# Two attention layers and a mixture of experts on one core: a new order of the second stage's steps, other orders of waits, and no unread products

**Trace summary.** How to read it: one execution, slowest core, us unless ns; L and a number is a source line. 1 busy time by engine, 2 the same in 40 slices (tenths; PEclk the granted TensorE clock), 3 DMA queues, 4 the chain that set the end, 5 groups by cost and what they waited for, 6 DMA issues and landing times.

```text
span 625.7 us, 13718 instructions
## 1 busy us (share of the span) xinstructions
PE 598.9 (96%) x4724; PEld 391.7 (63%) x4724; DVE 482.1 (77%) x1797; ACT 403.1 (64%) x690; POOL 316.7 (51%) x382
## 2 busy tenths in 40 slices
PE   7999998999999999999999999999999999999895
PEld 3576644445456676666666666666666656667785
DVE  2857879868678888977999798889888988853555
ACT  3564737455557686777677767686777666775653
POOL 7140252412333666455837474557555665665763
PEclk9999979589779998999999999999999999999998
DMA  8701004202400240034003400340133000000000
GB/s 301 252 3 35 1 3 158 47 3 103 104 2 2 104 104 1 2 121 104 4 2 120 104 1 3 136 89 1 46 117 63 3 19 3 3 3 18 1 18 18
DMA packets 25271, 34.69 MB, mean 55 GB/s; under 512 B 7849, under 2 KB 14450, under 8 KB 24946
## 3 DMA queue, kind: packets, MB, share of 16 engines
q1 hardware_dynamic: 24450, 33.80, 18.7%
q10 hardware_dynamic: 752, 0.01, 0.1%
HBM read 20.17 MB, written 13.11 MB: 53 GB/s over the span
## 4 chain that ended last, share of the span: by engine, by line
PE 73%; DVE 11%; ACT 3%; issue 3%; SPq 1%; POOL 1%; DMA 0%; DVEq 0%; ACTq 0%; POOLq 0%
PE turn L1197 18%; PE turn L1189 14%; PE psV L1253 11%; PE psS L1223 7%; PE psW L1241 7%; DVE psS L1475 4%; PE turn L1159 3%; PE turn L1139 2%; PE turn L1082 2%; PE turn L1170 1%; PE turn L1074 1%; DVE late L1540 1%; PE turn L1181 1%; PE turn L1142 1%; PE turn L1126 1%
## 5 line engine op out<-in xcount | busy, mean ns | idle before, releaser
L1475 DVE CUSTOM_DVE_ANT_0 psS<-psS,maskb 128x128 f32<-128x128 f32 (+1 forms) x498 | 232.1, 517 | 43.0 <-PE psS L1223 41.4
L1382 ACT ACTIVATE prob<-psW 128x1024 f32<-128x1024 f32 (+1 forms) x192 | 182.7, 952 | 79.3 <-PE psW L1241 78.7
L1036 POOL TENSOR_SCALAR_AFFINE_SELECT prob<-prob 128x512 f32<-128x512 f32 x128 | 80.1, 635 | 164.1 <-ACT prob L1382 163.3
L1197 PE MATMUL turn<-wexp,late 128*128 128x128 f32 x1016 | 129.9, 282 | 1.9 <-DVE late L1540 1.3
L1197 PEld LDWEIGHTS turn<-wexp,late 128*128 128x128 f32 x1016 | 119.8, 193 | 12.3 <-issue 6.3
L1540 DVE SCALAR_TENSOR_TENSOR late<-late,turn 128x512 f32<-128x512 f32 x128 | 87.0, 682 | 40.5 <-ACT late L1339 38.0
L1223 PE MATMUL psS<-kT,qT 24*128 24x256 f32 (+1 forms) x498 | 110.8, 415 | 5.5 <-DVE top L1475 3.7
L1339 ACT ACTIVATE late<-turn 128x512 f32<-128x512 f32 x128 | 76.5, 600 | 41.2 <-PE turn L1189 37.7
L1241 PE MATMUL psW<-qT,kT 26*128 26x256 f32 (+2 forms) x512 | 97.0, 411 | 3.3 <-ACT prob L1382 2.6
L1253 PE MATMUL psV<-prob,va 128*32 128x512 f32 (+3 forms) x1024 | 93.8, 463 | 0.0
L1051 POOL TENSOR_TENSOR late<-late 128x512 f32<-128x512 f32 x62 | 79.1, 1276 | 4.9
(11 more groups left out here) (283 smaller groups left out, 776.7 us busy)
## 6 DMA issues: line engine op xcount, KB each, us to landing
kT<-stackk SPq DMA_DIRECT2D x28, 192.0 KB
qT<-stackq SPq DMA_DIRECT2D x28, 192.0 KB
qT<-shiftT SPq DMA_DIRECT2D x256, 2.0 KB
stackk<-ks SPq DMA_DIRECT2D x7, 512.0 KB, 3.2
stackq<-qs SPq DMA_DIRECT2D x7, 512.0 KB, 4.2
prob<-in_xT SPq DMA_DIRECT2D x4, 512.0 KB, 6.4
X<-in_x SPq DMA_DIRECT2D x1, 2048.0 KB, 15.9
out<-late SPq DMA_DIRECT2D x8, 256.0 KB, 2.4
```

The costliest lines, as they stand in the source:

```text
L1036: pool.affine_select(out=blk, in_=blk, compare_op=ALU.is_ge, fill=0.0, base=0, pattern=[[0, 4], [1, P]], channel_multiplier=-1).then_inc(s ...
L1197: last = mm(into[:, D * c:D * c + D], hid[:, n % 2, k, P * c:P * c + P], wexp2[:, n, k, :], start=(k == 0), stop=(k == 1))
L1382: A(into, src, ACT.Exp).then_inc(s["exp_ready"], 1)
L1475: last = V.tensor_tensor_reduce(at, at, maskb[:, T - P * (c + 1):T], 1.0, BIG, ALU.add, ALU.max, top[:, u % 2, c, 2 * p + j:2 * p + j + 1])
```

**Old kernel.**

| what | value |
| --- | --- |
| median of 3 runs | 628.9 us (627.12 to 630.53) |
| span of the profiled execution | 625.7 us |
| TensorE matmul busy | 598.9 us (96%), 4724 instructions |
| VectorE busy | 482.1 us (77%), 1797 instructions |
| ScalarE busy | 403.1 us (64%), 690 instructions |
| GpSimd busy | 316.7 us (51%), 382 instructions |
| chain that ended last | PE 73%, DVE 11%, ACT 3%, issue 3% |

**Task.**

```python
def layer(x):                                   # x: (8, 512, 128)
    x = layernorm(x + gated_attention(x))       # first stage: 16 heads of 64, a gate keeps 32 tokens of a sequence
    x = x + causal_mla(rmsnorm(x, g1))          # second stage: 16 heads of 8, keys and values from a latent of 64
    x = x + experts(rmsnorm(x, g2))
    return layernorm(x)

def causal_mla(h):
    q, c = h @ Wq, h @ Wdkv
    k, v = c @ Wuk, c @ Wuv
    a = softmax(where(causal, q @ k.T / sqrt(8), -1e9))      # per head
    return (a @ v) @ Wo

def experts(h):                                 # every token runs all 8 experts, two get a weight
    top_v, top_i = top_k(h @ gate_w, 2)
    combine = scatter(softmax(top_v), top_i)
    hid = silu(einsum("td,edh->teh", h, w1))    # 8 experts, 256 hidden
    ye = einsum("teh,ehd->ted", hid, w2)
    return einsum("te,ted->td", combine, ye)
```

**Patch.** Nearly every number in the tables of places is another, so that the steps of the second stage interleave in another order on each engine; the amount of work is the same but for the 57 unread products, which are gone. For seven kinds of step TensorE now waits for the bank last and for its operand first; ScalarE waits for the product first in `hidden` and `sum`, and GpSimd for the bank's reader first in `add`. ScalarE's `weight` no longer waits for the value products of the group before; an assertion on the order of the places stands in its stead. The tables left out below change in the same way as those shown.

```diff
@@ -608,154 +608,161 @@
 
 AHEAD = 10
 WEIGHT_AT = [
-    0.021, -0.023, 0.172, 0.091, 0.147, 0.116,
+    0.231, 0.602, 0.481, 0.52, -0.229, 0.249,
 ]
 
 SCORE_AT = [
-    0.235, 0.285, 0.164, 0.086, 0.012, 0.113,
+    0.391, 0.471, -0.196, 0.27, 0.152, 0.069,
 ]
 
 MAXIMUM_AT = [
-    0.19, 0.195, 0.078, 0.31, 0.048, 0.568,
+    0.428, 0.26, -0.205, 0.249, 0.565, 1.255,
 ]
...
 UNIT_AT = [
-    14.615, 14.909, 15.962, 16.872, 17.392, 17.868, 20.157, 20.546, 21.905, 22.696, 23.886, 24.349, 25.857,
-    26.285, 28.022, 28.855, 29.343, 29.779, 31.595, 32.474, 33.025, 34.234, 35.443, 37.743,
+    13.867, 14.775, 15.031, 16.867, 17.871, 18.525, 20.377, 21.216, 21.41, 23.211, 23.363, 24.649, 27.011,
+    25.819, 27.855, 28.036, 29.681, 29.764, 31.756, 32.565, 33.072, 34.707, 35.365, 37.99,
 ]
...
 OF_SECOND = {
-    ("next", 0): -30.218, ("nextT", 0): -23.94, ("raw", 0): -21.191, ("raw", 1): -19.238, ("raw", 2): -18.432,
-    ("store", 0): -19.758, ("stack", 0): -17.091,
+    ("next", 0): -24.478, ("nextT", 0): -22.606, ("raw", 0): -21.531, ("raw", 1): -20.351, ("raw", 2): -18.28,
+    ("store", 0): -18.196, ("stack", 0): -17.298,
 }
 
 
...
-UNREAD_AT = [
-    -33.991, -32.16, -28.904, -19.356, -7.869, -7.51, 0.169, 3.334, 0.778, 0.967, 1.503, 8.507, 15.245, 16.842,
-    25.465, 26.856, 28.658, 35.691, 38.732, 38.748, 11.859, -1.985, 11.472, 14.597, 10.877, 59.509, 7.139,
-    9.369, 34.613, 26.457, 6.105, 0.338, -36.215, -4.344, -4.464, -4.162, 44.483, 31.13, -35.771, 3.143, 35.189,
-    59.962, 23.707, 32.019, 59.749, 28.671, 36.811, 1.384, 15.083, 23.228, 24.305, -16.8, -37.496, 3.42, 12.547,
-    3.368, -19.129,
-]
-
-
-OFFSET_EARLY = -6.602
-
-
-ROWS_FROM = -3.474
-
-ROWS_PITCH = 0.935
+UNREAD_AT = []
+
+
+OFFSET_EARLY = -3.635
+
+
+ROWS_FROM = -20.051
+
+ROWS_PITCH = 4.641
 
 
 IN_TURN = ("rest", "apply", "half parts", "half scores", "half outputs", "half delta", "turn", "attnT", "project", "tokensT", "logits", "keys", "queries", "nextT", "qkv", "raw",
            "hidden", "down")
 BANKS = 3
+OWN_WAIT_FIRST = ("turn", "attnT", "project", "tokensT", "logits", "nextT", "down")
+
+
+def values_lead_weights():
+
+    for i, (kcs, _) in enumerate(WEIGHTS):
+        for kc in kcs:
+            assert VALUE_AT[kc] < WEIGHT_STEPS + i + WEIGHT_AT[i]
+
+
+values_lead_weights()
+
 
...
@@ -1036,16 +1043,15 @@
                     pool.affine_select(out=blk, in_=blk, compare_op=ALU.is_ge, fill=0.0, base=0,
                                        pattern=[[0, 4], [1, P]], channel_multiplier=-1).then_inc(s["masked"], 1)
                 elif what == "add" and (b < B - 1 or n < NE - 2):
+                    wait_free(pool, "down", b, n)
                     if n == 0:
+                        pool.wait_ge(s["comb_ready"], b + 1)
                         pool.wait_ge(s["both_ready"], b + 1)
                     else:
                         pool.wait_ge(s["prod_used"], NE * b + n)
                     if n == NE - 1 and b + 2 < B:
 
                         pool.wait_ge(s["shift_ready"], NG * (b + 3))
-                    wait_free(pool, "down", b, n)
-                    if n == 0:
-                        pool.wait_ge(s["comb_ready"], b + 1)
                     own(pool.tensor_tensor(prod[:, n % 2, :, :], prod[:, n % 2, :, :],
                                            comb[:, :, n:n + 1].broadcast_to([P, C, D]), ALU.mult))
                     pool.tensor_tensor(acc[:, b % 2, :, :], acc[:, b % 2, :, :], prod[:, n % 2, :, :],
@@ -1058,12 +1064,17 @@
         def _(pe):
             mm, tr = nc.tensor.matmul, nc.tensor.transpose
 
+            def bank_is_left(step):
+
+                if bank_of[step][1]:
+                    pe.wait_ge(is_free(*step), bank_of[step][1])
+
             for place, step in enumerate(order):
                 what, b, n = step
                 if what in IN_TURN:
                     into = bank(*step)
-                    if bank_of[step][1]:
-                        pe.wait_ge(is_free(*step), bank_of[step][1])
+                    if what not in OWN_WAIT_FIRST:
+                        bank_is_left(step)
 
                 if what == "apply":
                     i, a = divmod(b, HB)
...
@@ -1155,28 +1167,33 @@
                 elif what == "turn":
 
                     pe.wait_ge(s["oT_sb"], NG * b + n + 1)
+                    bank_is_left(step)
                     for c in range(C):
                         last = tr(into[:, P * c:P * c + P], oT[:, n, P * c:P * c + P], ident[:, :])
                     last.then_inc(is_full(*step), 1)
                 elif what == "attnT":
-                    for g in range(NG):
+                    for g in reversed(range(NG)):
                         wait_free(pe, "turn", b, g)
+                    bank_is_left(step)
                     for c in range(C):
                         last = tr(into[:, P * c:P * c + P], attn[:, c, :], ident[:, :])
                     last.then_inc(is_full(*step), 1)
                 elif what == "project":
                     wait_free(pe, "attnT", b, 0)
+                    bank_is_left(step)
                     for c in range(C):
                         last = mm(into[:, D * c:D * c + D], attnT[:, P * c:P * c + P], wo[:, :], start=True,
                                   stop=True)
                     last.then_inc(is_full(*step), 1)
                 elif what == "tokensT":
                     pe.wait_ge(s["t_ready"], b + 1)
+                    bank_is_left(step)
                     for c in range(C):
                         last = tr(into[:, P * c:P * c + P], t[:, c, :], ident[:, :])
                     last.then_inc(is_full(*step), 1)
                 elif what == "logits":
                     wait_free(pe, "tokensT", b, 0)
+                    bank_is_left(step)
                     for c in range(C):
                         last = mm(into[:, NE * c:NE * c + NE], tT[:, P * c:P * c + P], wgate[:, :], start=True,
                                   stop=True)
@@ -1189,8 +1206,9 @@
                         last = mm(into[:, :], w[:, e, P * k:P * k + P], v[:, :], start=(i == 0), stop=(i == 2))
                     last.then_inc(is_full(*step), 1)
                 elif what == "down":
-                    for k in range(2):
+                    for k in (1, 0):
                         wait_free(pe, "hidden", b, 2 * n + k)
+                    bank_is_left(step)
 
                     for c in range(C // 2 if (b, n) == (B - 1, NE - 1) else C):
                         for k in range(2):
@@ -1332,17 +1350,17 @@
                     act.wait_ge(s["lg_shift"], b + 1)
                     A(ex[:, :, :], lgx[:, :, :], ACT.Exp).then_inc(s["lg_exp"], 1)
                 elif what == "hidden":
+                    wait_full(act, "hidden", b, n)
                     if b or n >= 2:
                         before = 2 * NE * b + n - 2
                         wait_free(act, "hidden", before // (2 * NE), before % (2 * NE))
-                    wait_full(act, "hidden", b, n)
                     A(tanh[:, n % 2, :], bank("hidden", b, n)[:, :], ACT.Tanh, scale=0.5).then_inc(s["tanh_ready"], 1)
                     if (b, n) == (B - 1, 2 * NE - 1):
 
                         A(spare3[:, :], keep["eps"][:, :], ACT.Sqrt)
                 elif what == "sum" and (b < B - 1 or n < NE - 2):
+                    wait_full(act, "down", b, n)
                     wait(act, "prod_used", NE * b + n - 1)
-                    wait_full(act, "down", b, n)
                     A(prod[:, n % 2, :, :], bank("down", b, n)[:, :].rearrange("p (c d) -> p c d", d=D),
                       ACT.Copy).then_inc(is_free("down", b, n), 1)
                 elif what == "norm root" and b == B - 1:
@@ -1371,7 +1389,6 @@
                 elif what == "weight":
                     g, i = divmod(n, WEIGHT_STEPS)
                     kcs, p = WEIGHTS[i]
-                    wait(act, "pv_done", C * (NG * b + g - 1) + kcs[-1] + 1)
                     act.wait_ge(s["st_ps"], WEIGHT_STEPS * NG * b + n + 1)
                     if len(kcs) == 2:
                         into = prob[:, kcs[0]:kcs[0] + 2, 2 * p:2 * p + 2, HALF:T].rearrange("p k j t -> p j k t")
```

More of the change, by code:

```diff
@@ L610 @@
 WEIGHT_AT = [
-    0.021, -0.023, 0.172, 0.091, 0.147, 0.116,
+    0.231, 0.602, 0.481, 0.52, -0.229, 0.249,
 ]
 SCORE_AT = [
-    0.235, 0.285, 0.164, 0.086, 0.012, 0.113,
+    0.391, 0.471, -0.196, 0.27, 0.152, 0.069,
 ]
 MAXIMUM_AT = [
-    0.19, 0.195, 0.078, 0.31, 0.048, 0.568,
+    0.428, 0.26, -0.205, 0.249, 0.565, 1.255,
 ]
 UNIT_AT = [
-    14.615, 14.909, 15.962, 16.872, 17.392, 17.868, 20.157, 20.546, 21.905, 22.696, 23.886, 24.349, 25.857,
-    26.285, 28.022, 28.855, 29.343, 29.779, 31.595, 32.474, 33.025, 34.234, 35.443, 37.743,
+    13.867, 14.775, 15.031, 16.867, 17.871, 18.525, 20.377, 21.216, 21.41, 23.211, 23.363, 24.649, 27.011,
+    25.819, 27.855, 28.036, 29.681, 29.764, 31.756, 32.565, 33.072, 34.707, 35.365, 37.99,
 ]
 GATE_AT = [
```

(76 more changed lines are left out.)

**Effect.** Slower: a run takes 2.4% more time than it did.

The kernel with the change takes 644.46 us (641.77 to 646.08, 4 runs) where the kernel before took 628.99 us (627.12 to 630.53, 4 runs of the same session). The ratio is 1.0244, with a 95% interval from 1.02 to 1.0289. The forecast was 621 us and faster.

The account below looks back on a forecast made before the run. The prediction took TensorE to bound the kernel wherever the change acts. From 628.9 us it took 8 (unread products), 3 (waits) and 4 (order) and added 7 (clock): 621 us, between 604 and 642 us.

Parts of the forecast that it names:

- a better order gives 4 us: In the new interleaving of expert and attention steps: a better order fills only what TensorE's busy figure hides, gaining 4 us.
- 8 us of gain: Mostly between 50 and 200 us: removing the 57 unread products, 22.58 us of TensorE, takes 8 us off the path.
- 7 us of loss by the clock: Before 200 us: without the unread products some stretches are granted the 1.2 GHz level for longer, costing 7 us.
- The danger that was named as the strongest: From 130 to 200 us: without unread products the clock stays at about 0.5 instead of 0.89, giving 637 us.
- 3 us were forecast: At the turn banks, hidden products and their tanh: reordered waits gain 3 us, little being on the path with TensorE saturated.
- 204 us of expert products: On TensorE: 128 hidden steps at 0.705 us and 64 down steps at 1.78 us make 204 us of its 599 us.

**Why the prediction was wrong.**

**The main cause of the slowdown is the new interleaving, above all of the repeating part.** With all new places but the old waits and the old unread products the kernel took 648.18 us against 628.87 us (ratio 1.0264). With the new places of the repeating part alone, start and last batch as before, it took 651.53 us against 629.44 us (ratio 1.0329). The time per batch, read between the 17th and the 25th of ScalarE's copies of value products, where the granted clock is 1.00, was then 62.4 us, as it is in the changed kernel (62.2 us), where it was 59.9 us before. The changed kernel's lag behind the old one grows by 10 us from the 9th of these copies to the last, and some 3 us come back at the end. The first copy came 7.6 us late. That goes with the new start: the first copy was 5.0 to 7.6 us late in the five kernels profiled with it, and -0.5 to 3.8 us in the five changed ones with the old start. But it is no separate part of the slowdown, since the new repeating part behind the old start was 9.3 us late at the 9th copy, with nothing lost at the first, and the kernel was no faster for it.

**The step that failed: "a better order gives 4 us".** The prediction took it that a new order could only fill what the busy figure hides, and gave it a gain. It costs. TensorE was over 99% busy before, so the old order already hid nearly every dependence; that a different order would move this for the better had no row behind it. Over the two batches between the 17th and the 25th copy TensorE did 976 matmuls before, in 118.85 us of busy time and 0.90 us of idle time; in the changed kernel it did 978, in 121.93 and 2.52 us, at the same clock. So idle time explains 1.6 us of the 4.7 us, and the other 3.1 us stand inside the busy figure. That they are matmuls which queue or overlap less is an inference. The sign of this term, and not its size alone, was wrong.

**How an order costs time, as far as it was shown.** A score step needs its pair of banks back from the maxima of the one before, and a weight step needs the exponentials of the one before. In the stretch from 230 to 530 us the weight loads of score steps waited 9.1 us in total for the maxima before and 34.2 us after, 34.1 us with the new repeating part alone. This is what a list with too little other work between two such steps would show. Moving only the third score step, its maximum and the fifth weight step of each group nearer to their forerunners, in the old kernel, made it 1.2% slower (637.01 us against 629.93 us, 61.5 us a batch). The Trainium skill says in "PSUM — Partial Sum Buffer", in the section on "Engine vs sequencer instructions", that the queues of ScalarE, VectorE and GpSimd are strictly first in, first out, and that matmuls start and complete in program order. The trace agrees: with the new expert places alone ScalarE sat idle 4.41 us for the down products, though the scores of a weight step had been ready for the last 3.4 us of it; their exponentials stood behind in its list.

**What is not settled.** Putting those three numbers back into the changed kernel repaired nothing (646.21 us against 629.93 us, 62.1 us a batch), so these steps are not what holds it up; other pairs were not tried. Putting back the five attention tables gave 709.0 us, the attention and the expert tables together 709.65 us; the new expert places in the old kernel gave 702.02 us. These mixed sets ran at 71.6 to 73.0 us a batch, worse than both whole sets, and a part of it is the clock: TensorE was idle for 11.3 to 13.8 us of two batches in place of 0.9, and the granted clock was 0.94 or 0.95 in place of 1.00. With attention and expert tables both put back, one cause is seen: once a batch GpSimd stood 3.3 to 4.4 us for a step that the new list puts ahead of a mask, and TensorE 3.43 us for that mask. Which steps hold the changed kernel at 62.2 us, and what part of the late first copy is the clock and what part the order, stays open.

**Unread products: the size of each half was a guess, the net was near.** The prediction set 8 us of gain against 7 us of loss by the clock. Leaving the 57 products out of the old kernel lowered the granted clock from 0.84 to 0.70 between 60 and 200 us, and the kernel took 629.74 us against 628.87 us (ratio 1.0019, 0.9977 to 1.0061): a net of about zero, which does not exclude the gain of 1 us that was forecast. Only this sum was measured; neither half was measured by itself, so that the net came near proves neither. The danger that was named as the strongest (the clock staying at about 0.5 from 130 to 200 us, 637 us) did not come: from 130 to 200 us the clock was 0.70 without the products and the kernel no slower, and in the changed kernel it was 0.80. The time came out on that side for another reason.

**Waits: 3 us were forecast, none came.** With the new orders of waits alone, and ScalarE's wait for the value products gone, the kernel took 629.22 us against 628.87 us (ratio 1.0004, 0.9965 to 1.0042).

**Two readings of the rows.** The prediction called what is left of TensorE's 599 us behind the 204 us of expert products attention; score, weight and value products together are 301.6 us, and the rest holds the first stage, the projections and the unread products too. It also took 4 us of unread products out of the stretch from 130 to 200 us, where they held TensorE 7.13 us, about 6 us at full clock; its 637 us would be 635. Neither changes the outcome.

**The range.** The measured 644.46 us lies 2.46 us above its upper end. Three of the four terms of the sum were gains, and a list changed nearly everywhere had been given a gain of 4 us without a width of its own.

**What to carry to other kernels.**

Where one list of places fixes the order of all engines and the bounding engine is already 99% busy, a new list is a risk and no small plus: read its pace between two like marks in the steady part (here 59.9 us a batch against 62.2) before anything else, since totals mix it with the start and the clock. Swap all tables of the repeating part together: attention or expert places of one working order among those of the other gave 702 to 710 us, where the whole orders gave 629 and 644 us and the whole new repeating part behind the old start 652 us. Products run only to hold the clock up can be worth nothing even where the granted clock moves by 0.14, so take them out and measure before keeping or mourning them.

**What was not expected of the hardware.**

From 115 to 130 us before the change TensorE is busy for 5.00, 4.99 and 5.00 us of three windows of 5 us while the granted clock is 0.50, its lower level of 1.2 GHz; the busy figure of the records and the clock do not move together. And leaving out the 57 unread products lowered the granted clock from 0.84 to 0.70 over 140 us, which read as TensorE time is (0.84 - 0.70) x 140 = 20 us of full-clock work, less the products themselves, which held TensorE 21.38 us between 50 and 200 us. The kernel took as long as before (ratio 1.0019), and its copies of value products came 2.2 us late at the first and 4.1 us at the 9th, where a kernel that differs only in its waits showed 3.8 and 2.9 us: the two effects together are too small to be read from these runs.

With the attention and expert places of before in the changed kernel, five waits of 3.42 or 3.43 us of TensorE were each followed by at least 2.6 us at a granted clock of 0.50, in which TensorE was busy throughout: by estimate 1.3 us of TensorE time more than the wait itself (2.6 x 0.50).
